# Folded maxima for more of the heads, and a rearranged tail, in an eight-core decoder layer

### What does this kernel compute?

```python
def _L0_attn_ref(h, Wq, Wk, Wv, Wo):           # 16 query heads, 4 kv heads, width 128, window 64
    ...
    return attn @ Wo

def _L0_xattn_ref(x, context, ...):            # 16 heads of width 16, 256 queries
    ctx_img, ctx_txt = context[:, :257], context[:, 257:]          # 257 and 1344 keys
    q = rms_norm(linear(x, q_w, q_b), norm_q_w).reshape(B, L, 16, 16)
    ...
    out = (attention(q, k, v) + attention(q, k_img, v_img)).reshape(B, L, 256)
    return linear(out, o_w, o_b)

def _L0_ffn_ref(x, Wr, Wg, Wu, Wd):            # 8 experts, top 2, width 256
    ...
    for i in range(8):
        output = output + w_i * ((silu(x @ Wg[i]) * (x @ Wu[i])) @ Wd[i])
    return output

x = x + _L0_attn_ref(_layernorm(x), ...)       # x: (8, 256, 256)
x = x + _L0_xattn_ref(_layernorm(x), ctx_2048, ...)
x = x + _L0_ffn_ref(_layernorm(x), ...)
```

### What does the change do?

More heads are copied by ACT (6 for 5 in the maxima of phase 0, 2 for 1 in each other phase), into three buffers for two. Their maximum is taken by three in-place `tensor_tensor` maxima over halves (672, 336 and 168 columns, bf16) and a reduction of the last 168 columns. In the tail the first scaled half of the attention output goes back to PSUM, so that the sum reads one operand there; the inverse root of the first tile's layer norm goes to POOL, and POOL's last two weight splits move into the expert stage, in pieces of half the size. The down products of experts 5 and 6 come behind the last gate and up product, the last down product is split by row tile, and each tile is added and stored by itself. A few dummy matmuls go.

```diff
-COPIED = [(0, 2, 3, 5, 6), (3,), (3,), (3,)]
+COPIED = [(0, 2, 3, 4, 6, 7), (2, 5), (2, 5), (2, 5)]
+C_RING = 3
+FOLDS = 3
...
-    ev += [("mred", 0), ("warm", 4, 13), ("mpost", 0), ...
+    ev += [("mred", 0), ("warm", 4, 10), ("mpost", 0), ...
...
-    for at, steps in ((30, [("atr", 0)]), (32, [("oproj", 0)]), (33, [("ln3", 0)]), (35, [("cT", 0)])):
+    for at, steps in ((30, [("atr", 0)]), (31, [("oproj", 0), ("ln3", 0)]), (34, [("ln3a", 0)]), (35, [("cT", 0)])):
...
-    ev += [("pv", XSTEP - 1), ("oev", NPH - 1), ("warm", 0, 3), ("ws", 6), ("otr", NPH - 1), ("warm", 0, 8), ("atr", 1), ("warm", 0, 2), ("ws", 7),
+    ev += [("pv", XSTEP - 1), ("oev", NPH - 1), ("warm", 0, 3), ("otr", NPH - 1), ("warm", 0, 6), ("atr", 1), ("warm", 0, 2),
            ("oproj", 1), ("warm", 0, 18), ("ln3", 1), ("cT", 1), ("warm", 0, 3)]
 
-    for e in range(E + 1):
-        if e < E:
-            ev += [("gu", e)]
-        if e == 0:
-            ev += [("router",)]
-        if e:
-            ev += [("dn", e - 1)]
-        if e < E:
-            ev += [("hi", e)] + ([("gates",)] if e == 0 else [])
+    ev += [("gu", 0), ("router",), ("hi", 0), ("gates",)]
+    for e in range(1, E - 1):
+        ev += [("gu", e)] + ([("dn", e - 1)] if e < E - 2 else []) + [("hi", e)] + ([("ws", e + W_OWN + 1)] if e <= 2 else [])
+    ev += [("gu", E - 1), ("dn", E - 3), ("hi", E - 1), ("dn", E - 2)] + [("dl", t) for t in range(NT)]
...
-            wait_read(sp, "dn", E - 1)
-            sp.dma_start(out.rearrange("(t p) d -> p t d", p=P), X[:, :, :]).then_inc(stored, 16)
-            sp.wait_ge(stored, 16)
+            for t in range(NT):
+                wait_read(sp, "dl", t)
+                sp.dma_start(out[t * P:(t + 1) * P, :], X[:, t, :]).then_inc(stored, 16)
+            sp.wait_ge(stored, 16 * NT)
...
-                    text = copied[:, COPIES.index(arg) % 2, :, :].rearrange("p c n -> p (c n)")
-                    dve.tensor_scalar(text, text, NO_SCORE, NO_SCORE, ALU.max, ALU.max, accum_out=xmax[:, arg[0], arg[1], 0:1]).then_inc(copied_max, 1)
+                    text = copied[:, COPIES.index(arg) % C_RING, :, :].rearrange("p c n -> p (c n)")
+                    for k in range(1, FOLDS + 1):
+                        n = N_TXT >> k
+                        link(dve.tensor_tensor(text[:, 0:n], text[:, 0:n], text[:, n:2 * n], ALU.max))
+                    dve.tensor_reduce(xmax[:, arg[0], arg[1], 0:1], text[:, 0:n], X_AXIS, ALU.max).then_inc(copied_max, 1)
...
+                    scaled = [otmp.rearrange("p g (h d) -> p g h d", h=4), ov[:, 1, :, :, 0:XD]]
                     for kd in range(2):
-                        ins = dve.tensor_tensor(otmp[:, kd, :, :].rearrange("p g (h d) -> p g h d", h=4), ov[:, kd, :, :, 0:XD],
-                                                oinv[:, kd, :, :].unsqueeze(3).to_broadcast([P, 2, 4, XD]), ALU.mult)
...
+                        ins = dve.tensor_tensor(scaled[kd], ov[:, kd, :, :, 0:XD], oinv[:, kd, :, :].unsqueeze(3).to_broadcast([P, 2, 4, XD]), ALU.mult)
+                    ins.then_inc(o_scaled, 1)
+                    dve.wait_ge(o_scaled, arg[0] + 1)
+                    dve.tensor_tensor(attn[:, qt, P * half:P * (half + 1)].rearrange("p (g h d) -> p g h d", g=2, h=4), scaled[1], scaled[0],
+                                      ALU.add).then_inc(done, 1)
...
+                elif kind_ == "dl":
+                    t = arg[0]
+                    wait_full(dve, *e)
+                    wait_read(dve, "dn", E - 2)
+                    dve.scalar_tensor_tensor(out=X[:, t, :], in0=src[:, 0:D], scalar=gate[:, t, E - 1:E], in1=X[:, t, :],
+                                             op0=ALU.mult, op1=ALU.add).then_inc(done, 1)
...
+                elif kind_ == "ln3" and arg[0] == 0:
+                    pool.wait_ge(c_stats, 1)
+                    inverse_root(meanvar[:, 0, 1:2], 1.0, LN_EPS, rstd[:, 0:1]).then_inc(c_root, 1)
...
-                        ins = pool.tensor_tensor(w3p[ex][:, 1, j, :, :], w3[:, ex % W_RAW, j, :, :],
-                                                 w3p[ex][:, 0, j, :, :].bitcast(F32), ALU.subtract)
+                        for f in (range(FT) if ex >= W_OWN + 2 else [slice(0, FT)]):
+                            ins = pool.tensor_tensor(w3p[ex][:, 1, j, f, :], w3[:, ex % W_RAW, j, f, :],
+                                                     w3p[ex][:, 0, j, f, :].bitcast(F32), ALU.subtract)
```

More of the change, by code:

```diff
@@ L201, in schedule @@
         ev += [e] + ([("warm", 4, 1)] if e[0] == "mx" else [])
-    ev += [("mred", 0), ("warm", 4, 13), ("mpost", 0), ("warm", 4, 8), ("qr", 1), ("wd", 0), ("wd", 1), ("wrd",), ("xb", 0), ("xb", 1)]
+    ev += [("mred", 0), ("warm", 4, 10), ("mpost", 0), ("warm", 4, 8), ("qr", 1), ("wd", 0), ("wd", 1), ("wrd",), ("xb", 0), ("xb", 1)]
     mid = {s: [] for s in range(XSTEP)}
@@ L252 @@
          MISC1 | {"v": (4,), "o": (5,), "s": (0, 1), "t": (2, 3), "mx": (0, 1, 2, 3)},
-         MISC3 | {"st": (0, 2), "gu": (0, 2), "router": (7,), "dn": (4, 5)}]
+         MISC3 | {"st": (0, 2), "gu": (0, 2), "router": (7,), "dn": (4, 5), "dl": (5, 0)}]
 O_BANK = 6
@@ L374, in decoder_layer @@
             XT3 = sb("XT3", [P, 2, FT, S], F32R, stack=sc)
-            silu = sb("silu", [P, 2, FT * S], stack=sc)
-            hf = sb("hf", [P, 2, FT * S], stack=sc)
             hT = sb("hT", [P, 2, 2, FT, S], F32R, stack=sc)
+            w3 = sb("w3", [P, W_RAW, 3, FT, F], stack=sc)
             PX = sb("PX", [P, XP_RING, 2, 512], stack=sc)
+            silu, hf = PX[:, 0, :, :], PX[:, 1, :, :]
             Osb = sb("Osb", [P, 2, S], stack=sc)
-            copied = sb("copied", [P, 2, NCHK - 1, MAXN], BF16, stack=sc)
+            copied = sb("copied", [P, C_RING, NCHK - 1, MAXN], BF16, stack=sc)
             attn = sb("attn", [P, NT, D], stack=sc)
             oinv = sb("oinv", [P, 2, 2, 4], stack=sc)
-            otmp = sb("otmp", [P, 2, 2, 64], stack=sc)
+            otmp = sb("otmp", [P, 2, 64], stack=sc)
             wr = sb("wr", [P, FT, E], stack=sc)
@@ L386, in decoder_layer @@
             tri = sb("tri", [P, E, E], stack=sc)
-            w3 = sb("w3", [P, W_RAW, 3, FT, F], stack=sc)
             w3p = [sb(f"w3p{k}", [P, 2, 3, FT, F], F32R, stack=sc) for k in range(W_OWN)] + w3p
@@ L423, in decoder_layer @@
         qsq_done, q_parts, q_copied = sem("qsq_done"), sem("q_parts"), sem("q_copied")
-        copied_part, copied_max = sem("copied_part"), sem("copied_max")
+        copied_max = sem("copied_max")
         mneg_ready, m_rows = sem("mneg_ready"), sem("m_rows")
-        pv_done, o_evac, attn_part = sem("pv_done"), sem("o_evac"), sem("attn_part")
+        pv_done, o_evac, o_scaled = sem("pv_done"), sem("o_evac"), sem("o_scaled")
+        c_stats, c_root = sem("c_stats"), sem("c_root")
         load_w = [sem(f"load_w{i}") for i in range(W_RAW)]
@@ L770, in _ @@
                     u = arg[0]
-                    pe.wait_ge(attn_part, 2 * (u + 1))
+                    wait_all_read(pe, [("otr", 2 * u), ("otr", 2 * u + 1)])
                     for f in range(FT):
@@ L813, in _ @@
                                          lambda p: w3p[ex][:, p, 2, m, :], m == 0, m == FT - 1)
+                    mm.then_inc(done, 1)
+                elif kind_ == "dl":
+                    t, ex = arg[0], E - 1
+                    pe.wait_ge(c_hlo, ex + 1)
+                    for m in range(FT):
+                        mm = product(dst[:, 0:D], lambda p: hT[:, ex % 2, p, m, t * P:(t + 1) * P],
+                                     lambda p: w3p[ex][:, p, 2, m, :], m == 0, m == FT - 1)
                     mm.then_inc(done, 1)
@@ L911, in _ @@
                     wait_full(act, *e)
-                    if i >= 2:
-                        act.wait_ge(copied_max, i - 1)
-                    act.activation(copied[:, i % 2, arg[2], :], src[:, 0:MAXN], ACT.Copy).then_inc(done, 1)
+                    if i >= C_RING:
+                        act.wait_ge(copied_max, i - C_RING + 1)
+                    act.activation(copied[:, i % C_RING, arg[2], :], src[:, 0:MAXN], ACT.Copy).then_inc(done, 1)
                 elif kind_ == "st":
@@ L1146, in _ @@
                 elif kind_ == "ln3":
-                    wait_read(dve, "oproj", arg[0])
-                    layer_norm([arg[0]], XN3).then_inc(c_xn, 1)
+                    u = arg[0]
+                    wait_read(dve, "oproj", u)
+                    if u:
+                        layer_norm([u], XN3).then_inc(c_xn, 1)
+                    else:
+                        link(dve.bn_stats(stats[:, u, :], X[:, u, :]))
+                        dve.bn_aggr(meanvar[:, u, :], stats[:, u, :]).then_inc(c_stats, 1)
+                elif kind_ == "ln3a":
+                    u = arg[0]
+                    dve.wait_ge(c_root, 1)
+                    dve.tensor_scalar(XN3[:, u, :], X[:, u, :], meanvar[:, u, 0:1], rstd[:, u:u + 1], ALU.subtract, ALU.mult).then_inc(c_xn, 1)
                 elif kind_ == "cT":
```

### Where does the old version spend its time?

One profiled execution on the slowest core, in us unless ns is written; L12 is line 12 of the kernel. 1 busy time (PEld: TensorE's weight loads), 2 busy tenths in 40 slices (PEclk: granted clock), 3 DMA queues, 4 the chain that ended last, 5 costly groups with the idle time before them and its releaser, 6 DMA issues.

```text
span 282.7 us, 5781 instructions; the slowest of 8 cores (277.2 to 282.7 us)
## 1 busy us (share of the span) xinstructions
PE 243.2 (86%) x2326; PEld 173.9 (62%) x2326; DVE 155.4 (55%) x368; ACT 135.1 (48%) x267; POOL 65.4 (23%) x89
## 2 busy tenths in 40 slices
PE   1689999997888858879698999999889987999992
PEld 1256656576777746534355576675566743899992
DVE  0532338435873354598666979877851026275543
ACT  2022323475972243443366577667558952642320
POOL 5000230124130210024067724000019337000000
PEclk9999999999999999999989999999999999999999
DMA  5887996000002999999453030060002500000001
GB/s 113 209 250 127 275 297 134 2 0 2 0 0 53 135 121 121 120 123 124 79 189 114 2 114 2 0 199 29 3 3 75 154 2 0 0 2 0 2 0 37
DMA packets 18776, 22.73 MB, mean 80 GB/s; under 512 B 2395, under 2 KB 15388, under 8 KB 18750
## 3 DMA queue, kind: packets, MB, share of 16 engines
q1 hardware_dynamic: 18750, 22.37, 38.4%
HBM read 16.24 MB, written 0.26 MB: 58 GB/s over the span
## 4 chain that ended last, share of the span: by engine, by line
PE 61%; DVE 20%; DMA 6%; issue 5%; ACT 3%; SPq 2%; POOL 1%; DVEq 0%; ACTq 0%
PE psum L562 13%; PE psum L757 9%; PE psum L739 7%; PE psum L678 6%; PE psum L721 6%; PE psum L567 6%; DMA ctxk<-in_ctx 5%; PE psum L658 5%; DVE copied L1113 4%; DVE xmax L1109 4%; PE psum L648 2%; DVE PA L1026 2%; DVE ks_wq L1071 1%; PE psum L638 1%; DVE OT L1032 1%
## 5 line engine op out<-in xcount | busy, mean ns | idle before, releaser
L921 ACT ACTIVATE PX<-psum 128x1024 f32<-128x1024 f32 (+1 forms) x52 | 53.2, 1023 | 25.0 <-PE psum L739 24.4
L1109 DVE TENSOR_REDUCE xmax<-psum 128x1 f32<-128x448 f32 (+1 forms) x104 | 53.3, 556 | 16.6 <-PE psum L721 16.0
L757 PE MATMUL psum<-PX,Vc 128*17 128x128 f32 (+1 forms) x896 | 35.0, 278 | 1.0 <-ACT PX L921 0.5
L1264 POOL TENSOR_TENSOR w3p<-w,w3p 128x512 fp32r<-128x512 f32 x24 | 29.9, 1273 | 9.7 <-ACT w3p L939 9.2
L678 PE MATMUL psum<-ks_made 128*128 128x512 f32 (+2 forms) x56 | 26.5, 632 | 3.5 <-DMA ks_made<-in_wT_v 3.0
L757 PEld LDWEIGHTS psum<-PX,Vc 128*17 128x17 f32 (+1 forms) x896 | 20.1, 97 | 10.4 <-issue 6.4
L562 PE MATMUL psum<-XT,w3p 128*128 128x256 f32 x192 | 24.4, 283 | 0.3 <-issue 0.3
L562 PEld LDWEIGHTS psum<-XT,w3p 128*128 128x128 f32 x192 | 23.5, 191 | 0.8 <-issue 0.8
L1259 POOL CAST w3p<-w 128x1536 fp32r<-128x1536 f32 x6 | 8.8, 1472 | 58.9 <-PE psum L739 38.1
L721 PE MATMUL psum<-ks_wq,QS 112*128 112x448 bf16 x64 | 19.5, 349 | 3.3 <-DVE xmax L1109 3.2
L721 PE MATMUL psum<-ks_made,QS 112*128 112x448 bf16 x64 | 18.9, 337 | 1.5 <-ACT copied L914 0.7
(11 more groups left out here) (156 smaller groups left out, 372.9 us busy)
## 6 DMA issues: line engine op xcount, KB each, us to landing
ks_made<-kp SPq DMA_DIRECT2D x14, 200.1 KB, 9.9
ks_wq<-kp SPq DMA_DIRECT2D x14, 200.1 KB, 22.1
ks_wq<-in_L_attn_Wq SPq DMA_DIRECT2D x4, 512.0 KB, 10.7
wo<-in_L_attn_Wo SPq DMA_DIRECT2D x1, 2048.0 KB, 14.1
w<-in_L_ffn_Wg SPq DMA_DIRECT2D x8, 256.0 KB, 3.1
w<-in_L_ffn_Wu SPq DMA_DIRECT2D x8, 256.0 KB, 3.7
w<-in_L_ffn_Wd SPq DMA_DIRECT2D x8, 256.0 KB, 3.8
ctxk<-in_ctx SPq DMA_DIRECT2D x1, 768.0 KB, 15.1
```

What stands on the lines that cost most here:

```text
L757: mm = pe.matmul(OBv[32 * r:32 * r + VW, v // (MIX + 1), gg * P:(gg + 1) * P], Vc[0:kn, v, HH * half + h, :], PX[0:kn, s % XP_RING, gg, r ...
L921: act.activation(PX[0:kn, s % XP_RING, :, :], psum[0:kn, b:b + 2, :], ACT.Exp, scale=float(XD) ** -0.5).then_inc(done, 1)
L1109: dve.tensor_reduce(xmax[:, ph, h, c:c + 1], src[:, 0:MAX_CHUNKS[c][1]], X_AXIS, ALU.max).then_inc(done, 1)
L1264: ins = pool.tensor_tensor(w3p[ex][:, 1, j, :, :], w3[:, ex % W_RAW, j, :, :], w3p[ex][:, 0, j, :, :].bitcast(F32), ALU.subtract)
```

### How fast was the old version?

| | us |
|---|---|
| time, median of 3 runs | 283.97 (283.73 to 287.32) |
| the profiled execution | 284.5, span of its slowest core 282.7 (cores 277.2 to 282.7) |
| PE, DVE, ACT, POOL busy | 243.2, 155.4, 135.1, 65.4 |

### What happened to the run time?

The edit cost 2.0% of the run time.

The changed kernel takes 289.83 us (median of 5 runs, 288.42 to 296.4), the kernel before beside it 283.73. The ratio is 1.0202, interval 1.0158 to 1.0247: about 2% slower. Some executions of each of these kernels take longer, most of them with one die at a lower granted clock; the ratios leave them out, the medians hold all. Forecast were 279.2 us and a range of 275.8 to 282.2. The profiled execution took 296.4 us, because core 6 entered the cross attention some 8 us late; rows of after are therefore those of core 0 (span 285.7 us), and stages are given as medians over the eight cores.

A forecast was written before the change was run, and what follows sets the result against it. It took DVE to bound phase 0's maxima, its small operations the serial tail, and PE to be nearly always busy in the phases. 2.4 + 1.9 + 1.5 - 1 = 4.8 us gained gave 279.2 us, range 275.8 to 282.2.

The forecast's parts named there:

- The serial tail gains 2.4 us: Serial tail: without POOL's splits about 2.9 us of waiting goes, dummy matmuls keep some 0.5; gain 2.4 us.
- The end gains 1.9 us: End of the experts: two down products cover PE's 1.66 us wait, half of the add overlaps PE; gain 1.9 us.
- The maxima of phase 0 bind on DVE and gain 1.5 us: Phase 0: DVE binds; a copied head falls from 1.54 to 1.3 us with bf16 folds at double rate; gain 1.5.
- In the phases POOL holds folds and ACT delays exponentials, a loss of 1 us: Phases: POOL's splits hold folds up to 1.2 us each, ACT's second copied head delays exponentials; loss counted 1 us.
- DVE's relief by a copied head buys little: Phases: PE is busy 19.3 of 21 us and 20.4 of 21, so a head less (3 x 0.617 us) buys little.
- The strongest case against: Folds at single rate, held by POOL: phase 0 costs about 2.6 us, phases 5 more; about 287 us; slower 0.04.

### Why was the prediction wrong?

The kernel got 2% slower (ratio 1.0202, 1.0158 to 1.0247) where 279.2 us, a gain, was forecast. The largest single cause is the three-step fold of a copied head's maximum. Each fold reads two SBUF tensors, and while POOL splits expert weights it is held to the end of POOL's instruction: three folds took 4.23 us for 1.15, PE idled 4.45 us for a free bank behind them, and the first phase (from one copy of finished maxima, `mT`, to the next) went from 25.03 to 29.93 us. With one single-operand instruction in the folds' place and all else as changed the phase was 25.61 us and the kernel as fast as before the change (ratio 0.999); with the folds kept and POOL's splits of three experts left out the phase was 25.10. Added over the stages (medians over the cores, in us, of the time from the start of the maxima of phase 0 to the last addition: 166.6 before, 172.3 changed, 167.6 with plain maxima, 163.9 with the split of expert 3 and the load behind it early as well, 159.5 with the old list of copied heads on top) the whole account is:

| step, from the best kernel to the changed one | us |
|---|---|
| what is left with plain maxima, early split and few copied heads, against before (159.5 - 166.6) | -7.1 |
| more copied heads, in other places of a phase (163.9 - 159.5) | +4.4 |
| the split of expert 3 behind the root in POOL's order, and the load of expert 5 with it (167.6 - 163.9) | +3.7 |
| folds (172.3 - 167.6) | +4.7 |
| sum, as measured between before and after | +5.7 |

Point by point:

- *The serial tail gains 2.4 us, once POOL's splits are gone from it.* Right: 15.47 to 12.79 us, 2.7. The held operations fell from 1.24, 1.09 and 1.19 us to 0.29, 0.22 and 0.16; the first of them, a sum, also reads one operand from PSUM now, and no run parts this from the splits' move. The Trainium skill (SBUF — State Buffer, "SBUF: two separate sides") calls the port pair that DVE and GpSimd share an exclusive lock, which the one that starts first keeps for its whole instruction; on DVE's side it is taken by an operation in a two-port performance mode, or by one with two SBUF inputs against a GpSimd operation that reads SBUF. By that rule the trace agrees for the folds, which are held, and for the maximum with one tensor operand and an accumulator, which never is (1,545 ns in all twelve).
- *The end gains 1.9 us.* Right: the experts went from 34.37 to 32.42 us, 1.9.
- *The maxima of phase 0 bind on DVE and gain 1.5 us, as a copied head costs 1.3 us with folds at double rate.* Wrong: the stage was 23.32 us and became 23.49. DVE was busy for only 17.64 us of it before and for 16.80 after; it had 0.8 us less to do, and the stage did not follow. It does not bind there, nor does PE alone (19.61 and 19.11 us busy); which wait sets its length was not tried. The rate was as taken: 672 columns in 500 ns, and 1.08 us for all three folds. But with the closing reduction of 0.33 us and the waits between the four, a copied head takes 1.51 us from end to end, 0.2 more than forecast, for 1.55 with the one instruction. A directly reduced head takes about 1.6 us (three chunks, 0.54 from one start to the next).
- *In the phases POOL holds folds and ACT delays exponentials, a loss of 1 us.* This is the step that failed most: the phases lost 10.2 us (4.9, 1.6, 0.8 and 2.9). The mechanism of the hold was named, its size was missed: the folds cost 4.7 us. A hold of up to 1.2 us was known for one operation, and three linked folds queue for it three times in a row. The wait then passes on through the three banks of the maxima to PE, and the granted clock fell to 0.55 in the 4.7 us behind the idle time, so that eight score matmuls took 1.06 us instead of 0.61.
- *DVE's relief by a copied head buys little.* The sign was wrong. A second copied head in each phase, with the change of which heads are copied, costs 4.4 us in all: 1.1, 1.7 and 1.6 in the first three phases with plain maxima, and 4.6 us in all with folds. In the second phase PE idled 1.4 us for 0.2, with 1.2 of it put down to DVE's maxima and 0.2 to ACT, although ACT was busy 1.0 us more (16.15 for 15.14) and DVE 0.5 us less. The timeline reads so: DVE idles 1.86 us while a head is copied and then has that head's maximum and the next head's chunks to do at once, and PE waits 0.94 us for a bank. That this is the cause, and not the heads' places, is argued and not shown.
- *Not foreseen: POOL's queue.* The inverse root given to POOL at step 31 has the split of expert 3 behind it. POOL waited 46.8 us for the root's input, the split ran at 207 instead of 168 us, and SyncE, which goes through its list in order, issued three weight loads just ahead of the last phase's maxima: these left 0.45 us late, and PE could use them 4.1 us after their issue, for 2.2 before. The last phase took 24.28 us for 21.41. With the split, and the load of expert 5 that follows it, moved three steps forward and nothing else it took 21.41 again. Of the 3.7 us in the table 2.7 are this; 0.9 are in the third phase, where, with plain maxima, the late split held the layer norm's scaling (1.34 us for 0.41) and PE waited 0.96 us for it; with folds it held the last fold of a head there, 1.5 us for 0.25.
- *Not foreseen either: a gain in the third phase.* With plain maxima, the early split and one copied head it takes 23.57 us, 1.9 less than before. In the kernel before DVE works from 203.41 to 205.61 us on the root and norm of the first tile in this stage, and PE waits 1.77 us for the maxima behind it; with the root on POOL that wait is gone. That this is the cause is argued from the trace, and no run isolates it. The rest of the 7.1 us gained by that kernel is the tail, the experts and 0.6 us in the first phase, which is less than that phase differs between cores.

The strongest case against, 287 us with folds at single rate and held, was nearer to the result than the forecast, though with the wrong rate.

### What carries over to other kernels?

Before a single-operand operation is replaced by several with two SBUF operands, look at what GpSimd does in the same stretch: a saving of less than 0.05 us a head was bought with 4.7 us, and the kernel before already showed such operations held for over 1 us each. A step handed to an idle engine also delays everything behind it in that engine's order, and what waits on that in other queues; put steps that wait for late data behind those that can run early. Where two engines share the draining of a few banks, look at when each gets its work and not at the sum alone: here DVE had less to do with more copied heads, and the phases were longer. The kernel with the tail's changes alone, few copied heads and plain maxima took 276.77 us, 3% less than the kernel before.

### What did the runs show of the hardware?

- A DVE operation with two SBUF tensors is held by a plain one-input CAST on POOL as well as by its two-input subtraction: the last of the three folds begun at 145.13 us, 168 columns, took 1,387 ns for 245 and ended at 149.36, with POOL's CAST running from 147.70 to 149.26.
- A DVE operation with one SBUF tensor and two scalars per partition was held too: the scaling of a 128x256 fp32 tile took 1.34 to 1.36 us on all eight cores beside POOL's subtraction, and 0.40 to 0.41 with POOL idle.
- bf16 `tensor_tensor` from and to SBUF ran 672 columns in 500 ns, 336 in 333 and 168 in 245: 336 columns more cost 167 ns and 168 more cost 88, about two columns a nanosecond, and some 160 ns are left for each instruction.
- The granted clock fell to 0.71 in 4.4 us in which PE did nothing and to 0.55 in the 4.7 us of full work behind them, a mean near the lower level of 1.2 GHz.
- A 16-row transfer issued by SyncE right behind three weight loads could be used 4.1 us after its issue; with no load just ahead of it, at most 2.2 us after.
